# An output matrix over 112 rows, a residual moved from GpSimd to ScalarE, and ten accumulating transfers behind the last deviation

### What does this kernel compute?

```python
def layernorm(x): return (x - mean(x)) / sqrt(var(x) + 1e-5)

# x: (4, 1024, 1024), ctx: (4, 1024, 512), S = 64, factors: (8, 1024, 1024)
xn = layernorm(x)
a = tanh(xn @ Wa.T + ba)                    # (4, 1024, 64)
b = tanh(xn @ Wb.T + bb)
h[t] = a[t] * h[t - 1] + b[t]               # a scan over the 1024 tokens
x1 = x + xn + h @ Wout.T + bout             # the residual of the mixer is x + xn
q, k = ctx @ Wq.T + bq, ctx @ Wk.T + bk
x2 = x1 + layernorm(x1) @ softmax(q @ k.T).T
out = x2 + layernorm(x2) @ sum(factors) / sqrt(8) + bias
```

### What was edited?

`wout` is padded with zero rows from 97 to 112 rows in memory and in SBUF; the computation still reads the first 97. The residual x + xn is computed as x * (rstd + 1) + shift by one ScalarE activation per tile, right behind the tile's normalisation, with rstd + 1 from a small GpSimd operation. GpSimd no longer adds the residuals, and issues the first ten accumulating DMAs directly behind the eighth deviation; before, the first four stood between the residual additions, and six followed.

```diff
--- before.py
+++ after.py
@@ -39,6 +39,7 @@
 F_HALVES, F_PIECES = D // HALF, 2
 F_ROWS = KD // F_PIECES
 BIAS_HI, BIAS_LO = S, S + 32
+WOUT_ROWS = 112
 
 
 
@@ -69,7 +70,7 @@
     ctx_in = given("ctx_in", (SHARE, 2, P, KC // 2, HALF))
     wq_in, wk_in = given("wq_in", (P, KC, E)), given("wk_in", (P, KC, E))
     wab_in = given("wab_in", (P, KD, 2 * S))
-    wout_in = given("wout_in", (BIAS_LO + 1, D))
+    wout_in = given("wout_in", (WOUT_ROWS, D))
     cols_in = given("cols_in", (P, 4))
     fbias_in = given("fbias_in", (D,))
     f_in = given("f_in", (F_HALVES, F_PIECES, R, P, F_ROWS * HALF))
@@ -112,7 +113,7 @@
         wabT = sb("wabT", [P, KD, 2 * S])
 
         mix_w = wqkT[:, :, :, :].rearrange("p i k e -> p (i k e)").bitcast(F16).rearrange("p (a d) -> p a d", a=2)
-        woutT = sb("woutT", [BIAS_LO + 1, D])
+        woutT = sb("woutT", [WOUT_ROWS, D])
         hs = sb("hs", [S, FRONT * P + OWN * P])
 
         mix_hs = sb("mix_hs", [P, 2, OWN * P], F16)
@@ -132,6 +133,7 @@
         neg_max, row_sum, row_inv = sb("neg_max", [P, MT]), sb("row_sum", [P, MT]), sb("row_inv", [P, MT])
         inv_spread = sb("inv_spread", [P, MT, P])
         inv_all = sb("inv_all", [P, T])
+        grown = sb("grown", [P, XT])
         w_most = sb("w_most", [P, MATRICES, 4])
         w_s = sb("w_s", [P, MATRICES, 5])
 
@@ -142,6 +144,7 @@
         f_loaded = [sems(f"f_loaded{h}_", F_PIECES) for h in range(F_HALVES)]
         f_added = [sems(f"f_added{h}_", F_PIECES) for h in range(F_HALVES)]
         stored = sem("stored")
+        ln_grown = sem("ln_grown")
 
         pool_consts, ident_ready, ones_ready = sem("pool_consts"), sem("ident_ready"), sem("ones_ready")
 
@@ -244,6 +247,8 @@
                 gp.wait_ge(ln_spread, n + 1)
                 gp.tensor_tensor(rstd[:, n:n + 1], spread[:, n:n + 1], minus_half[:, :], ALU.pow).then_inc(ln_rstd, 1)
                 gp.wait_ge(ln_rstd, n + 1)
+                if FRONT <= n < XT:
+                    gp.tensor_scalar(grown[:, n:n + 1], rstd[:, n:n + 1], 1.0, None, ALU.add).then_inc(ln_grown, 1)
                 gp.tensor_scalar(shift[:, n:n + 1], moments[:, n, 0:1], rstd[:, n:n + 1], -1.0, ALU.mult, ALU.mult)\
                   .then_inc(ln_shift, 1)
 
@@ -269,12 +274,7 @@
 
             for n in range(XT):
                 deviation(n)
-            for t in range(OWN):
-
-                gp.wait_ge(xn1_ready, FRONT + t + 1)
-                gp.tensor_tensor(rows[:, t, :], rows[:, t, :], xn1[:, t, :], ALU.add).then_inc(residual_ready, 1)
-                add_factors(1)
-            add_factors(6)
+            add_factors(10)
             for t, n in enumerate((2, 3, 4, 5)):
                 deviation(XT + t)
                 add_factors(n)
@@ -310,7 +310,13 @@
                 if n < FRONT:
                     normalise(n, front[:, n, :], front[:, n, :]).then_inc(xn1_ready, 1)
                 else:
-                    normalise(n, xn1[:, n - FRONT, :], rows[:, n - FRONT, :]).then_inc(xn1_ready, 1)
+                    t = n - FRONT
+                    normalise(n, xn1[:, t, :], rows[:, t, :]).then_inc(xn1_ready, 1)
+
+                    act.wait_ge(ln_grown, t + 1)
+                    act.wait_ge(xn1_ready, n + 1)
+                    nc.scalar.activation(rows[:, t, :], rows[:, t, :], ACT.Identity, bias=shift[:, n:n + 1],
+                                         scale=grown[:, n:n + 1]).then_inc(residual_ready, 1)
 
             def normalise_x1(t):
 
@@ -551,7 +557,7 @@
             def mixer_max():
                 dve.wait_ge(wout_loaded, 16)
                 dve.wait_ge(mix_consts, 2)
-                largest(MIXER, 0, slice(0, BIAS_LO + 1), woutT[:, :])
+                largest(MIXER, 0, slice(0, BIAS_LO + 1), woutT[0:BIAS_LO + 1, :])
 
             def largest_spread(n):
 
@@ -879,7 +885,8 @@
     blocked = lambda w: np.ascontiguousarray(w.T.reshape(w.shape[1] // P, P, w.shape[0]).transpose(1, 0, 2))
     shared = dict(
         wq_in=blocked(wq), wk_in=blocked(wk), wab_in=blocked(np.concatenate([wa, wb])),
-        wout_in=np.concatenate([wout.T, bout[None], np.zeros((BIAS_LO - BIAS_HI - 1, D), np.float32), bout[None]]),
+        wout_in=np.concatenate([wout.T, bout[None], np.zeros((BIAS_LO - BIAS_HI - 1, D), np.float32), bout[None],
+                                np.zeros((WOUT_ROWS - BIAS_LO - 1, D), np.float32)]),
         fbias_in=fbias,
         f_in=np.ascontiguousarray(factors.reshape(R, F_PIECES, F_ROWS, P, F_HALVES, HALF).transpose(4, 1, 0, 3, 2, 5))
         .reshape(F_HALVES, F_PIECES, R, P, F_ROWS * HALF))
```

### Where does the old version spend its time?

One profiled execution on the slowest core, in us unless ns is written; L12 is line 12 of the kernel. 1 busy time (PEld: TensorE's weight loads), 2 busy tenths in 40 slices (PEclk: granted clock), 3 DMA queues, 4 the chain that ended last, 5 costly groups with the idle time before them and its releaser, 6 DMA issues.

```text
span 246.3 us, 2306 instructions; the slowest of 8 cores (241.2 to 246.3 us)
## 1 busy us (share of the span) xinstructions
PE 190.3 (77%) x717; PEld 97.2 (39%) x717; DVE 113.6 (46%) x160; ACT 72.7 (30%) x79; POOL 57.7 (23%) x75
## 2 busy tenths in 40 slices
PE   7977300999999991489899708629996959999994
PEld 6425100744744540436454205203533433544441
DVE  1055003681993894066704010478592089378111
ACT  0047500377675630371510031000733023142000
POOL 1013000219922120411412024001321672300000
PEclk9997955688888886578888855855886777899999
DMA  6995899400999999999999999999999970012221
GB/s 161 296 332 168 265 282 337 156 27 9 196 213 214 214 213 214 214 216 214 216 217 213 213 214 213 214 214 209 193 206 198 196 154 0 0 43 88 86 84 44
DMA packets 8317, 44.06 MB, mean 179 GB/s; under 512 B 1041, under 2 KB 1041, under 8 KB 4210
## 3 DMA queue, kind: packets, MB, share of 16 engines
q0 software_dynamic: 4032, 29.36, 58.4%
q1 hardware_dynamic: 4274, 14.56, 18.7%
HBM read 41.82 MB, written 2.10 MB: 178 GB/s over the span
## 4 chain that ended last, share of the span: by engine, by line
DMA 65%; PE 19%; issue 4%; POOL 4%; SPq 2%; DVE 2%; ACT 1%; POOLq 0%; DVEq 0%; ACTq 0%
DMA f_sum<-f_in 51%; PE ps_rows L706 16%; DMA woutT<-wout_in 13%; PE ps_turn L688 3%; POOL rows L291 2%; SPq L216 1%; DVE stats L458 1%; POOL rows L275 1%; PE ps_rows L723 1%; SPq L207 1%; POOL f_sum L266 1%; ACT front L307 1%; ACT f_first L307 1%; DVE w_most L544 0%; POOL rstd L245 0%
## 5 line engine op out<-in xcount | busy, mean ns | idle before, releaser
L706 PE MATMUL ps_rows<-pt_hi,turned_b 128*128 128x512 f16 x128 | 50.0, 464 | 9.1 <-DVE turned_b L516 9.1
L266 POOL DMA_DIRECT2D f_sum<-f_in x28 | 25.8, 989 | 94.1 <-DMA f_sum<-f_in 94.1
L688 PE MATMUL ps_turn<-ident,front 128*128 128x128 f32 x96 | 18.4, 359 | 17.7 <-ACT front L307 17.7
L706 PE MATMUL ps_rows<-pt_lo,turned_b 128*128 128x512 f16 x64 | 29.9, 467 | 0.0
L307 ACT ACTIVATE front<-rows,shift,rstd 128x1024 f32<-128x1024 f32 x8 | 9.9, 1240 | 66.1 <-POOL shift L247 66.1
L706 PEld LDWEIGHTS ps_rows<-pt_hi,turned_b 128*128 128x128 f16 x128 | 14.7, 115 | 30.9 <-issue 30.9
L706 PE MATMUL ps_rows<-f_first,turned_a 128*128 128x512 f16 x96 | 25.0, 424 | 0.0
L688 PEld LDWEIGHTS ps_turn<-ident,front 128*128 128x128 f32 x96 | 15.5, 186 | 22.8 <-issue 22.5
L245 POOL TENSOR_TENSOR rstd<-spread,minus_half 128x1 f32<-128x1 f32 x16 | 11.1, 695 | 52.9 <-DVE spread L465 52.9
L706 PE MATMUL ps_rows<-f_sum,turned_a 128*128 128x512 f16 x96 | 20.9, 379 | 0.0
L544 DVE TENSOR_REDUCE w_most<-f_sum 128x1 f32<-128x2048 f32 x4 | 9.1, 2283 | 22.0 <-DMA f_sum<-f_in 22.0
(11 more groups left out here) (75 smaller groups left out, 231.0 us busy)
## 6 DMA issues: line engine op xcount, KB each, us to landing
f_sum<-f_in POOLq DMA_DIRECT2D x28, 1024.0 KB, 14.2
f_sum<-f_in SPq DMA_DIRECT2D x4, 1024.0 KB, 21.5
turned_b<-ctx_in SPq DMA_DIRECT2D x4, 512.0 KB, 7.0
front<-x_in SPq DMA_DIRECT2D x4, 512.0 KB, 11.6
rows<-x_in SPq DMA_DIRECT2D x4, 512.0 KB, 21.6
out<-rows SPq DMA_DIRECT2D x8, 256.0 KB, 2.2
wabT<-wab_in SPq DMA_DIRECT2D x1, 512.0 KB, 13.4
fbias_all<-fbias_in SPq DMA_DIRECT2D x1, 512.0 KB, 19.2
```

What stands on the lines that cost most here:

```text
L266: gp.dma_start(f_sum[:, h, a * F_ROWS * HALF:(a + 1) * F_ROWS * HALF], f_in[h, a, r], accum_op=ALU.add).then_inc(f_added[h][a], 16)
L688: last = nc.tensor.transpose(ps[:, k * P:(k + 1) * P], src[:, k * P:(k + 1) * P], ident[:, :])
L706: done = mm(ps, stationary(a), moving(b), start=first and n == 0, stop=last and n == 2)
```

### What were the times without the change?

| What | Value |
|---|---|
| Time, median of 3 executions | 246.87 us (246.67 to 247.23) |
| Span of the profiled execution, slowest core (4) | 246.3 us |
| Spans of the eight cores | 241.2 to 246.3 us |
| TensorE busy, whole span | 190.3 us (77%) |
| Software DMA queue (the 28 accumulating DMAs) | 29.36 MB |
| Hardware DMA queue (loads and stores) | 14.56 MB |
| Issue of `wout` by SyncE, its transfer in the chain | 7.7 us, 33.1 us |
| `wab`, issued just before it: issue to landing | 13.4 us |
| First and last issue of an accumulating DMA | 58.6 us, 193.2 us |
| One ScalarE pass over a tile of `rows` (line 307) | 1.24 us |
| One residual addition on GpSimd (line 275) | 2.36 to 3.29 us |

### Did it help?

The kernel now needs 5.5% less time.

| | Before | After |
|---|---|---|
| Time, median of 5 executions | 246.67 us (246.23 to 247.23) | 235.12 us (231.75 to 237.58) |
| Span of the profiled execution, slowest core | 246.3 us (core 4) | 234.8 us (core 2), its time 236.36 us |
| Spans of the eight cores | 241.2 to 246.3 us | 227.1 to 234.8 us |
| `wout` landed | 40.8 us | 24.9 us |
| Last issue of an accumulating DMA, range over the cores | 189.8 to 193.2 us | 174.2 to 177.9 us |

The kernel is faster: the ratio is 0.9451 (95% interval 0.938 to 0.9521), and the medians differ by 246.67 - 235.12 = 11.55 us. The ratio leaves out the two executions after that took over 1.5% longer than the fastest, 237.58 us and the profiled one of 236.36 us, and rests on the other three, 231.75 to 235.12 us.

A forecast was written before the change was run, and what follows sets the result against it. The bound was the stream of factor additions, 28 MB at 214 GB/s, and the TensorE work held to it. The stream starting 18.6 us earlier was expected to give 17 us at the end: 246.9 - 17 = 230 us, range 226 to 237 us.

The forecast's parts named there:

- The main cause: Load of wout before the stream: 97 rows sit on few DMA engines; 112 rows land near 25 us, not 40.8 us.
- The wait that the chain showed: VectorE's maximum and TensorE's transpose wait for wout; TensorE then held only by projections to 27.0 us, 16 us gained.
- The start of the stream: Factor additions reach full rate near 43 us in place of 61.6 us; plain loads end near 42 us.
- The residual off GpSimd: Ten issues start after the eighth deviation at 40.7 us, without residual additions of 2.4 to 3.3 us between them.
- ScalarE's four passes: Four added passes of 1.24 us, 5 us, absorbed by TensorE's 8.7 us of idle before 101.8 us.
- Behind that all is held to the stream as before: After TensorE's idle before 101.8 us, all work stays held to the stream, so 17 us are gained at the end.

### Why was the prediction right?

It forecast 230 us, in 226 to 237 us; 235.12 us was measured. The cause of the gain was right; of the 17 us that it forecast 11.55 us came, because one term was too large and one step failed.

**The main cause.** It said that the late landing of `wout` held the start of the 28 accumulating transfers, because 97 rows went to few DMA engines, and that 112 rows would land near 25 us. That held: they landed at 24.9 us. With the padding alone the kernel took 230.45 us, where the kernel before took 245.57 us on the same chip; everything else of the change without the padding took 244.36 us, 1.2 us less. So the padding, which lands `wout` 16 us earlier, is the cause of the measured outcome. That the count of rows does it, and not their bytes, was shown by the change with 98 rows in place of 112: it took 231.07 us on that chip and had `wout` in SBUF by 24.6 us. These are stretches of the kernel before from 47 us on (the columns are the busy time of TensorE, its weight loads, VectorE, ScalarE, GpSimd, then granted clock, share of the 16 DMA engines, GB/s):

```profile
49.00:51.00 2.00, 2.00 (x6) 0.92 (x5) 1.76 (x3) 0.44 (x1) 0.26 (x1) 1.00 0.07 29
51.00:53.00 2.00, 2.00 (x5) 0.85 (x4) 1.79 (x5) 2.00 (x4) 0.55 (x1) 0.86 0.07 29
53.00:55.00 2.00, 2.00 (x7) 0.91 (x6) 1.81 (x4) 2.00 (x3) 0.26 (x1) 0.81 0.06 25
```

A share of 0.06 to 0.07 reads as one engine of sixteen (1/16 = 0.0625), still working at 25 to 29 GB/s when the other fifteen are done; the profile doesn't name the engine. At that rate 388 KB take 14 to 16 us, an estimate from these rows; at a sixteenth of the 337 GB/s of all engines between 12 and 16 us they would take 19 us. `wout` came 16 us late.

The Trainium skill, page DMA: Bandwidth & Descriptors, section Why a DMA increments its semaphore by 16 and not by 1, has the rule: a transfer runs on the largest number of engines, up to 16, that divides the size of its slowest dimension, and 127 partitions go to a single one. By it 97 rows take one engine, 98 take 14 and 112 take 16. This case agrees: the share of one sixteenth is seen with 97 rows, and the landing is near 25 us with 98 and with 112. No other count was run, so 14 engines are not told from, say, 7.

**The wait that the chain showed.** The prediction put the delay on the wait of VectorE and TensorE for `wout` (16 us gained there, from 42.95 to 27.0 us; measured 27.14 us). The size was right and the picture incomplete. With that wait taken away and the 97 rows kept, the kernel took 245.88 us, as before: VectorE waited 17.46 us for the first tile of x issued behind `wout`. The slow load holds up what is queued behind it. The first tile of x was issued at 8.2 us and landed 33.7 us later; after the change the four tiles took 17.6 to 21.3 us. SyncE was held up too. These are its four issues of x, before and after (start, length):

```profile
8.16 19.52 SPq L220 DMA_DIRECT2D rows<-x_in  x4
```

```profile
8.50 2.72 SPq L223 DMA_DIRECT2D rows<-x_in  x4
```

That the later loads wait because each has a share on the engine that `wout` holds fits these numbers; it is a reading, as the profile doesn't show the engines one by one.

**The start of the stream.** "The stream reaches its full rate near 43 us, 18.6 us earlier", with the plain loads in at 42 us. This step was mis-sized by 2 to 3 us. The eighth deviation came as forecast (39.6 us for 40.7 us) and so did the first issue (39.7 us), but the plain loads were not in. The third issue waited until 44.6 us for its piece, and the rate was still 250 GB/s, above the stream's 214 GB/s, between 46 and 48 us. From the fourth to the tenth issue the stream is 16.1 to 16.8 us earlier, not 18.6 us. At the last issue it is 15.6 us, between the slowest core before and the slowest core after. The 17 us that were forecast at the end lack 1.4 us by this.

**The residual off GpSimd.** The prediction let the missing 2.4 to 3.3 us between the issues count for part of the 18.6 us. They count for next to nothing beside the padding: with the residual additions left in place the fourth issue came at 52.84 us, without them at 52.14 us. On one chip the kernel took 230.45 us with the additions left on GpSimd, and 231.07 us with the whole change at 98 rows.

**ScalarE's four passes.** It said that TensorE's idle time before the first tile of x1 takes these 5 us. It did: 8.7 us of idle became 5.7 us. What ended it was a pass of ScalarE that waited for a deviation, and this stood on GpSimd right behind the tenth issue, as before.

**"Behind that all is held to the stream as before."** The work behind the last accumulating transfer was to take as long as before. This step failed for half of the cores, and it is most of the difference between 230 and 235 us. Here are cores 2 and 4 after, from 198 us to 214 us, TensorE alone (busy, granted clock, DMA share, GB/s); core 2 first:

```profile
198.00:206.00 8.00, 8.00 (x37) 0.81 0.09 33
206.00:214.00 8.00, 8.00 (x32) 0.81 0.18 65
```

```profile
198.00:206.00 8.00, 8.00 (x39) 1.00 0.09 34
206.00:214.00 8.00, 8.00 (x38) 1.00 0.43 133
```

Both are full of matmuls. Core 4 has the full level of 2.4 GHz; core 2 stands at 0.81 of it, above the 1.2 GHz level and below the full one. Core 2 takes 22.48 us for the last 96 matmuls, core 4 takes 20.88 us. From the last issue to the end the four cores with the lower clock (2, 3, 6, 7) take 56.0 to 57.2 us, the other four 50.3 to 51.8 us; in the kernel before all eight took 51.4 to 54.0 us. The level of 0.81 isn't new. This is core 4 before (columns as in the first rows of this section):

```profile
205.00:213.00 8.00, 8.00 (x32) 3.34 (x31) 6.14 (x8) 1.24 (x1) 3.16 (x3) 0.81 0.00 0
213.00:221.00 8.00, 8.00 (x42) 4.10 (x41) 3.82 (x9) 3.33 (x4) 0.00 (x0) 0.99 0.09 33
```

Before, cores 2 to 7 left the level for good at 212 to 214 us, 20 to 23 us behind their last issue; after, cores 2, 3, 6 and 7 left it only at about 218 us, 40 to 44 us behind theirs. So on the slowest cores the last issue came 15.6 us earlier and the rest took 4.1 us longer (57.2 us on core 2, 53.1 us on core 4 before), which makes the 11.5 us between the spans. Over the cores the last issue came 14 to 17 us earlier on seven and 12 us on core 0. With 98 rows, on another chip, all cores had 0.97 or more in this stretch; they took 50.5 to 51.7 us, and the kernel took 231.07 us, 14.5 us less than before on that chip. What decides which cores are lowered, and in which execution, stays open. The executions of one kernel differ in time: this one ranges from 231.75 to 237.58 us.

### What carries over to other kernels?

Look at the row count of every load before its bytes: 97 rows, a count with no divisor up to 16 but 1, landed 16 us later here than 98 or 112, and held up the loads issued behind them. When a chain of waits names one late load, ask what was queued behind it; taking away the wait alone bought nothing here. And when work is moved off an engine that feeds full DMA queues, count only the time in which those queues would have stood empty: here the 2.4 to 3.3 us taken from between the first issues bought 1.2 us with 97 rows of `wout` and nothing that shows with 98.

### What did the runs show of the hardware?

- 388 KB in 97 rows took 33.1 us from issue to landing with other loads queued beside them, 448 KB in 112 rows 17.1 us. The slow load also held the issuer behind it: single issues of x on SyncE took up to 13.7 us, with 112 rows at most 0.9 us.
- A third level of the granted clock, 0.81, between 1.2 and 2.4 GHz, held for whole stretches of 8 us, before and after the change, on cores whose TensorE was busy all the time. The Trainium skill, page TensorE: Matmul & The Clock Gate, Part 1: The HAM clock gate, names 13/16 of the full clock as a peak-current limit of a whole die when three or more of its cores run dense matmuls. The level agrees (13/16 = 0.8125).
